# Embedding fields looked up by matmuls with whole tables, and K in larger transfers

**Trace summary.** One profiled execution on the slowest core, in us unless ns is written; L12 is line 12 of the kernel. 1 busy time (PEld: TensorE's weight loads), 2 busy tenths in 40 slices (PEclk: granted clock), 3 DMA queues, 4 the chain that ended last, 5 costly groups with the idle time before them and its releaser, 6 DMA issues.

```text
span 89.7 us, 1202 instructions; the slowest of 8 cores (81.3 to 89.7 us)
## 1 busy us (share of the span) xinstructions
PE 60.2 (67%) x246; PEld 28.6 (32%) x246; DVE 52.5 (59%) x82; ACT 51.5 (57%) x395; POOL 57.8 (64%) x78
## 2 busy tenths in 40 slices
PE   0000548307689997399788995999789897059691
PEld 0000333002425331145132352853222253057670
DVE  0000103050597751999999999339999999980010
ACT  5000111001111343989989999599999999993311
POOL 3578777662477582588898989928999999500000
PEclk9999999999999999965999999579999999985999
DMA  0988897998888878787887796000000000000000
GB/s 9 177 198 165 259 237 164 259 212 225 237 214 203 227 192 267 169 143 249 113 197 200 215 237 195 1 0 0 0 0 0 4 0 7 0 0 0 0 0 0
DMA packets 6555, 11.15 MB, mean 124 GB/s; under 512 B 1266, under 2 KB 1283, under 8 KB 6548
## 3 DMA queue, kind: packets, MB, share of 16 engines
q1 hardware_dynamic: 5524, 10.03, 42.8%
q0 software_dynamic: 1024, 1.05, 6.6%
HBM read 11.07 MB, written 0.00 MB: 123 GB/s over the span
## 4 chain that ended last, share of the span: by engine, by line
ACT 43%; PE 28%; DMA 17%; issue 7%; DVE 2%; SPq 2%; DVEq 0%; ACTq 0%
ACT prod L335 39%; DMA k_sb<-kmat_dram 17%; PE unit_ps L257 15%; PE h_ps L278 6%; PE turn_ps L244 3%; PE unit_ps L309 2%; ACT field_t L324 2%; PE unit_ps L299 1%; DVE prod L372 1%; SPq L182 1%; ACT z_t L324 1%; PE turn_ps L314 0%; SPq L173 0%; DVE h L396 0%; ACT h L355 0%
## 5 line engine op out<-in xcount | busy, mean ns | idle before, releaser
L372 DVE TENSOR_TENSOR prod<-unit_ps,rows 128x896 f32<-128x896 f32 (+6 forms) x40 | 39.6, 1004 | 27.2 <-issue 14.1
L257 PE MATMUL unit_ps<-k_sb,field_t 64*128 64x448 f32 (+6 forms) x160 | 43.3, 646 | 11.0 <-DMA k_sb<-kmat_dram 4.6
L335 ACT ACTIVATE prod<-prod 128x64 f32<-128x64 f32 x184 | 44.2, 245 | 0.3 <-issue 0.3
L195 POOL DMA_INDIRECT rows<-tbl_dram,idx x32 | 30.4, 951 | 12.8 <-issue 6.4
L335 ACT ACTIVATION_READ_ACCUMULATOR prod<-prod 128x1 f32 x184 | 35.2, 191 | 0.1
L257 PEld LDWEIGHTS unit_ps<-k_sb,field_t 64*128 64x128 f32 x160 | 16.0, 230 | 27.7 <-issue 14.1
L203 POOL TENSOR_TENSOR prod<-prod 128x256 f32<-128x256 f32 (+2 forms) x26 | 20.1, 785 | 5.1 <-DVE prod L372 4.3
L324 ACT COPY field_t<-turn_ps 128x128 f32<-128x128 f32 x16 | 4.1, 259 | 30.3 <-PE turn_ps L244 15.5
L387 DVE TENSOR_REDUCE z<-prod 128x10 f32<-128x160 f32 (+10 forms) x40 | 17.0, 443 | 0.0
L244 PE MATMUL turn_ps<-ident,rows 128*128 128x128 f32 x16 | 6.6, 414 | 10.7 <-DMA rows<-tbl_dram,idx 9.2
L278 PE MATMUL h_ps<-z_t,w_sb 128*128 128x128 f32 x32 | 6.1, 350 | 5.2 <-ACT z_t L324 5.2
(11 more groups left out here) (15 smaller groups left out, 6.8 us busy)
## 6 DMA issues: line engine op xcount, KB each, us to landing
k_sb<-kmat_dram SPq DMA_DIRECT2D x32, 256.0 KB
w_sb<-w_dram SPq DMA_DIRECT2D x4, 256.0 KB
w_pack<-w_dram SPq DMA_DIRECT2D x1, 514.0 KB
rows<-tbl_dram,idx POOLq DMA_INDIRECT x32, 3.7
cw_sb<-cw_dram SPq DMA_DIRECT2D x1, 34.0 KB
idx<-ids_dram SPq DMA_DIRECT2D x1, 16.0 KB, 2.0
ctx_sb<-ctx_in_dram SPq DMA_DIRECT2D x1, 8.0 KB
y_dram<-y_sb SPq DMA_DIRECT2D x1, 0.5 KB
```

Of the source, the lines that this page charges most:

```text
L195: nc.gpsimd.indirect_dma_start(out=rows[:, f, :], out_offset=None, in_=tables[f], in_offset=bass.IndirectOffsetOnAxis(ap=idx[:, f:f + 1], ...
L257: last = nc.tensor.matmul(unit_ps[:, u % UNIT_SLOTS, n, 0:(r1 - r0) * EMBED], field_t[half, k, :], k_sb[half, cols], start=True, stop=True)
L335: last = nc.scalar.activation(terms, terms, ACT.Copy, accum_out=z[:, col:col + 1])
L372: nc.vector.tensor_tensor(prod[:, u % PROD_SLOTS, :, 0:r1 - r0, :].rearrange("p h r j -> p h (r j)"), unit_ps[:, u % UNIT_SLOTS, :, 0:n], ...
```

**Timings so far.**

- time, median of 3 runs: 91.19 us (90.57 to 91.84)
- profiled execution: its time, span of its slowest core: 91.47 us, 89.7 us
- spans of its cores: 81.3 to 89.7 us
- busy: TensorE, VectorE, ScalarE, GpSimd: 60.2, 52.5, 51.5, 57.8 us
- gathers on GpSimd (32): 30.4 us, 951 ns each
- chain that ended last: ScalarE 43%, TensorE 28%, DMA 17%
- moved by DMA: 11.15 MB

**Computes.**

```python
# 32 tables of 1000 to 125000 rows x 64 f32; ids [1024, 32]; dense_ctx [1024, 16]
e = jnp.stack([tbl_0[ids[:, 0]], ..., tbl_31[ids[:, 31]]], axis=1)   # [1024, 32, 64]
ROW, COL = np.triu_indices(32, k=1)                                  # 496 pairs of fields
kp = jnp.einsum('bpj,ipj->bpi', e[:, ROW], kernel)                   # kernel [64, 496, 64]
z = jnp.sum(kp * e[:, COL], axis=-1)                                 # [1024, 496]
h = jnp.concatenate([z, dense_ctx], axis=1)
h = jnp.maximum(h @ W_top1 + b_top1, 0.0)                            # 512
h = jnp.maximum(h @ W_top2 + b_top2, 0.0)                            # 256
y = h @ W_top3                                                       # [1024, 1]
```

**Change tried.** The fields are reordered so that small tables stand at pairs 1, 3 and 5. These six fields are no longer gathered. Each pair of tables is loaded whole (1024 rows each, 1024 columns of SBUF in all); the ids are spread over the partitions by a matmul with a row of ones; VectorE compares them with the row numbers, which gives a matrix of ones and zeros; 16 matmuls pick the turned rows out of the tables; and a transpose turns them back for VectorE. The other 26 gathers have a memset or a fold between any two, and 10 of them wait for no unit. K, w1 and the tables come in pieces of 1024 columns (the first two and the last of K of 512), two under way. The blocks that were zero are left out of K: 37 units instead of 40, one of which ("inner") holds the products within the pairs. The context goes through the last block of z, and the bias of layer 1 through ScalarE's activation, instead of the matmuls that opened layer 1. ScalarE's shares of the sums are set anew, and TensorE gets matmuls with zeros at the start and while the last products are made.

```diff
+ORDER = [0, 1, 2, 4, 3, 5, 7, 9, 6, 8, 11, 18, 10, 12, 13, 14, 15, 16, 17, 19] + list(range(20, 32))
+assert sorted(ORDER) == list(range(FIELDS))
+LOOKED = [1, 3, 5]
+LOOK_BLOCKS = 8
+LOOK_ROWS = LOOK_BLOCKS * P
...
+WIDTH = [2 * k for k in range(PAIRS)]
+K_AT = [EMBED * k * (k - 1) for k in range(PAIRS + 1)]
+INNER, INNER_AT = "inner", K_AT[PAIRS]
+K_COLS = INNER_AT + EMBED * PAIRS // 2
+CTX_AT = FIELDS * (FIELDS - 1) // 2
...
-PIECE, FLIGHT = 512, 3
-K_PIECES = K_COLS // PIECE
-assert K_COLS == K_PIECES * PIECE
-STREAM = [("k", n) for n in range(K_PIECES - 6)]
-for _q in range(ZBLOCKS):
-    STREAM += [("w1", _q)] + [("k", n) for n in range(K_PIECES - 6 + 2 * _q, min(K_PIECES - 4 + 2 * _q, K_PIECES))]
+ORDER = [0, 1, 2, 4, 3, 5, 7, 9, 6, 8, 11, 18, 10, 12, 13, 14, 15, 16, 17, 19] + list(range(20, 32))
+assert sorted(ORDER) == list(range(FIELDS))
+LOOKED = [1, 3, 5]
+LOOK_BLOCKS = 8
+LOOK_ROWS = LOOK_BLOCKS * P
+WIDTH = [2 * k for k in range(PAIRS)]
+K_AT = [EMBED * k * (k - 1) for k in range(PAIRS + 1)]
+INNER, INNER_AT = "inner", K_AT[PAIRS]
+K_COLS = INNER_AT + EMBED * PAIRS // 2
+CTX_AT = FIELDS * (FIELDS - 1) // 2
+ZBLOCKS = (CTX_AT + CTX) // P
+assert CTX_AT + CTX == ZBLOCKS * P
+PIECE, FLIGHT = 1024, 2
...
+STREAM = []
+for _i in range(len(LOOKED)):
+    STREAM += [("table", _i), ("k", K_ORDER[_i])]
+STREAM += [("k", n) for n in K_ORDER[len(LOOKED):]] + [("w1", n) for n in range(W1_PIECES)]
...
+UNITS.insert(len(UNITS) + 1 - _n, (INNER, 0, BANK_BLOCKS))
...
+GATHER_FREE, GATHER_LEAD = 8, 5
+FOLD_BEHIND = 2
+IDLE = 3 * P
...
-    _share = (0 if _u < EARLY else 0.30 if _k < 5 else 0.50 if _k < 8 else 0.40 if _u < TWICE[0]
+    _share = (0 if _u < EARLY else 0.60 if _u < FIRST_UNIT[5] else 0.50 if _u < FIRST_UNIT[8] else 0.40 if _u < TWICE[0]
...
+    if _k in LOOKED:
+        IN_FRONT[FIRST_UNIT[_k]].append(("look", _k))
+        if _k == 1:
+            IN_FRONT[0] += [("pair", 0), ("warm", 2)]
+        IN_FRONT[FIRST_UNIT[_k] + 1].append(("back", _k))
+    elif _k - 1 in LOOKED:
+        IN_FRONT[FIRST_UNIT[_k - 1]].append(("pair", _k))
+    else:
+        IN_FRONT[FIRST_UNIT[_k] - TURN_LEAD[_k]].append(("pair", _k))
...
+Z_LAG = [23, 14]
...
+WARM_BEGIN = 1
+WARM_END = [2, 1, 1]
...
+                if kind == "table":
+                    sp.dma_start(look_table[:, 2 * n:2 * n + 2, :, :].rearrange("p f q j -> p (f q j)"),
+                                 tables[2 * LOOKED[n]]).then_inc(piece_loaded[at % FLIGHT], 16)
+                elif kind == "k":
+                    sp.dma_start(k_sb[:, K_CUTS[n]:K_CUTS[n + 1]],
+                                 kmat[:, K_CUTS[n]:K_CUTS[n + 1]]).then_inc(piece_loaded[at % FLIGHT], 16)
...
-            for f in range(2 * GATHER_LEAD):
-                gather(f)
-            for u in range(NUNITS):
-                k = UNITS[u][0] + GATHER_LEAD
-                if u in FIRST_UNIT and k < PAIRS:
-                    pool.wait_ge(unit_done, u + 1)
-                    gather(2 * k)
-                    gather(2 * k + 1)
-                if u in FOLDED:
-                    fold(u)
+            idles = 0
+            for f in range(2 * GATHER_FREE):
+                if f // 2 not in LOOKED:
+                    if f > 0:
+                        nc.gpsimd.memset(idle[:, :], 0.0).then_inc(idled, 1)
+                        idles += 1
+                        pool.wait_ge(idled, idles)
+                    gather(f)
+            for u in range(NUNITS + FOLD_BEHIND):
+                second = None
+                for k in range(GATHER_FREE, PAIRS):
+                    if u == FIRST_UNIT[k - GATHER_LEAD]:
+                        pool.wait_ge(unit_done, u + 1)
+                        gather(2 * k)
+                        second = 2 * k + 1
+                if u - FOLD_BEHIND in FOLDED:
+                    fold(u - FOLD_BEHIND)
+                elif second is not None:
+                    nc.gpsimd.memset(idle[:, :], 0.0).then_inc(idled, 1)
+                    idles += 1
+                    pool.wait_ge(idled, idles)
+                if second is not None:
+                    gather(second)
...
+            def spread_ids():
+                pe.wait_ge(ones_row_set, 1)
+                for n, cols in enumerate([slice(0, 2 * P), slice(2 * P, 2 * len(LOOKED) * P)]):
+                    pe.wait_ge(look_row_set, n + 1)
+                    nc.tensor.matmul(ids_ps[n], ones_row[:, :], look_row[:, cols],
+                                     start=True, stop=True).then_inc(ids_spread, 1)
+            def look_up(k):
+                i = LOOKED.index(k)
+                wait_pieces(("table", i))
+                pe.wait_ge(ones_found, 2 * i + 2)
+                if i > 0:
+                    pe.wait_ge(look_kept, i)
+                for q in range(LOOK_BLOCKS):
+                    for n in range(2):
+                        last = nc.tensor.matmul(look_ps[EMBED * n:EMBED * (n + 1), :], look_table[:, 2 * i + n, q, :],
+                                                ones[:, 2 * i + n, q, :], start=q == 0, stop=q == LOOK_BLOCKS - 1)
+                last.then_inc(looked, 1)
+            def turn_back(k):
+                pe.wait_ge(look_kept, LOOKED.index(k) + 1)
+                wait_turn_bank(("back", k))
+                nc.tensor.transpose(turn_bank, field_t[:, k, :], ident[:, :]).then_inc(turned, 1)
...
+            def make_inner(u):
+                wait_pieces(("k", K_PIECES - 1))
+                pe.wait_ge(prod_done, u - UNIT_SLOTS + 1)
+                for b in range(BANK_BLOCKS):
+                    for n in range(2):
+                        half = slice(EMBED * n, EMBED * (n + 1))
+                        cols = slice(b * EMBED, (b + 1) * EMBED)
+                        last = nc.tensor.matmul(unit_ps[:, u % UNIT_SLOTS, n, cols],
+                                                field_t[half, BANK_BLOCKS * n + b, :],
+                                                k_sb[half, INNER_AT + b * EMBED:INNER_AT + (b + 1) * EMBED],
+                                                start=True, stop=True)
+                last.then_inc(unit_done, 1)
...
+                if u == UNIT_SLOTS - 1:
+                    pe.wait_ge(ones_found, 2 * len(LOOKED))
...
-            def open_layer1():
-                pe.wait_ge(cw_loaded, 16)
-                pe.wait_ge(ctx_loaded, 16)
-                for m in range(H1 // P):
-                    nc.tensor.matmul(h1_ps[:, m, :], cw_sb[:, m * P:(m + 1) * P], ctx_sb[:, :],
-                                     start=m == 0, stop=False, skip_group_check=True)
...
+            def warm(times):
+                for n in range(times):
+                    nc.tensor.matmul(unit_ps[:, 0, 0, :], zeros[:, 0:P], zeros[:, :], start=True, stop=True)
+            pe.wait_ge(zeros_set, 1)
+            warm(WARM_BEGIN)
+            spread_ids()
...
+            for i, passes in enumerate(WARM_END):
+                pe.wait_ge(prod_done, NUNITS - len(WARM_END) + 1 + i)
+                for n in range(passes):
+                    nc.tensor.matmul(warm_ps, zeros[:, 0:P], zeros[:, :], start=True, stop=True)
...
+                if kind == "look":
+                    act.wait_ge(looked, LOOKED.index(n) + 1)
+                    nc.scalar.copy(field_t[:, n, :], look_ps).then_inc(look_kept, 1)
+                    return
...
+            act.wait_ge(look_ids_loaded, 16)
+            for cols in [slice(0, 2 * P), slice(2 * P, 2 * len(LOOKED) * P)]:
+                nc.scalar.copy(look_row[:, cols], look_idx[:, cols]).then_inc(look_row_set, 1)
...
+                if u in FIRST_UNIT[1:] and k - 1 in LOOKED:
+                    dve.wait_ge(kept, TURNS.index(("back", k - 1)) + 1)
...
+            def find_ones(n):
+                shape = [P, LOOK_BLOCKS, P]
+                dve.wait_ge(ids_spread, 1 if n < 2 else 2)
+                of_field = ids_ps[0][:, n * P:(n + 1) * P] if n < 2 else ids_ps[1][:, (n - 2) * P:(n - 1) * P]
+                nc.vector.tensor_tensor(ones[:, n, :, :], of_field.unsqueeze(1).to_broadcast(shape),
+                                        numbers[:, :].unsqueeze(2).to_broadcast(shape),
+                                        ALU.is_equal).then_inc(ones_found, 1)
...
+            for n in range(4):
+                find_ones(n)
             for u in range(NUNITS):
                 multiply(u)
+                if u == 0:
+                    for n in range(4, 2 * len(LOOKED)):
+                        find_ones(n)
```

More of the change, by code:

```diff
@@ L10, with k_piece @@
 PAIRS = FIELDS // 2
[L14 to L18, removed]
-PIECE, FLIGHT = 512, 3
-K_PIECES = K_COLS // PIECE
-assert K_COLS == K_PIECES * PIECE
-STREAM = [("k", n) for n in range(K_PIECES - 6)]
-for _q in range(ZBLOCKS):
-    STREAM += [("w1", _q)] + [("k", n) for n in range(K_PIECES - 6 + 2 * _q, min(K_PIECES - 4 + 2 * _q, K_PIECES))]
+ORDER = [0, 1, 2, 4, 3, 5, 7, 9, 6, 8, 11, 18, 10, 12, 13, 14, 15, 16, 17, 19] + list(range(20, 32))
[11 more added lines that the diff above has]
```

(155 more changed lines are left out.)

52 lines of the change are left out of this document (30 added, 22 removed).

**Forecast.** The prediction took VectorE and ScalarE as the bound after the ramp, so an earlier ramp counts. From 91.2 us it took 6 for the ramp, added 1 for DMA and GpSimd, took 0.5 for the end: 85.7 us, range 82.5 to 90.

**After the run.** Change in run time: -4.1%.

| | before | after |
|---|---|---|
| time, median (4 runs each) | 91.39 us (90.57 to 91.84) | 87.97 us (87.46 to 88.92) |
| profiled execution: its time, span of its slowest core | 91.47, 89.7 us | 88.23, 86.4 us |
| median span of the cores of die 0, of die 1 | 82.1, 87.7 us | 82.1, 85.0 us |
| busy: TensorE, VectorE, ScalarE, GpSimd | 60.2, 52.5, 51.5, 57.8 us | 67.0, 57.0, 53.7, 60.9 us |
| moved by DMA | 11.15 MB | 12.25 MB |

The ratio is 0.959, 95% interval 0.950 to 0.968: 3.4 us faster. One more execution of the changed kernel, at 90.47 us, is not in its median; with it the median would be 88.23 us. A median is of all executions listed, while a ratio is of those alone that were not in the chip's slower state, and is left out where hardly any were.

The account below looks back on a forecast made before the run.

Parts of the forecast that it names:

- What bounds the kernel: After the ramp, from 36.0 to 79.5 us, VectorE (busy 40.6 us of 43.5) and ScalarE (41.9) set the time.
- ScalarE's work as hardly changed: Sums on ScalarE: 186 instead of 184, so only how early the ramp hands units over counts.
- The ramp, 6 us forecast: Start of the kernel: pairs 1, 3 and 5 need no gather, so pair 5 starts 6 us earlier.
- The first unit of pair 5: In the ramp: starts near 20.5 us instead of 26.84 us.
- the look-ups: In the ramp: 16 matmuls at 0.47 us, 7.5 us in sequence or 3.8 if halves overlap; taken as 4.
- a search for ones: On VectorE: six at about 1.2 us each, 7 us in all, four before the first unit, in idle time.
- the gaps: In the ramp: a memset between gathers, which then start an estimated 1.7 us apart, from 3.0 us.
- 1 us taken off for the DMA and for GpSimd: 1.2 MB more DMA goes ahead of later pieces, and gathers hold GpSimd while folds are wanted: 1 us lost.
- The end, 0.5 us forecast: End of the kernel: about 0.5 us gained because the opening matmuls of layer 1 go.
- The strongest way to slower: Look-ups don't overlap, at 0.47 us a matmul: pair 5 near 32 us, kernel 96 us; slower at all: 0.10.

**Why the prediction was right in its range, and wrong in its sum.**

The main cause of the 3.4 us, as far as runs show it, is the end of the kernel: where the warming matmuls stand. The kernel before with only them exchanged (four of 512 columns while the last products are made, instead of three of 128 right ahead of the last turn of z) took 89.83 us beside 91.45; the changed kernel with the old ones back took 91.58 beside 91.45, so by the medians nothing of the gain was left. The exchange is worth 1.6 us by itself and all of the gain in the changed kernel. The rest is argued from one pair of traces: ScalarE's last sum ends 2.3 us earlier, 1.26 us of it from the ramp, and what follows that sum takes 5.9 instead of 6.8 us. The earlier sums bring nothing while the old end stands behind them, for it then takes 8.1 to 10.4 us.

- **What bounds the kernel: right, with an engine left out.** ScalarE and VectorE are full in the middle, before and after. But the prediction treated GpSimd as worth a fraction of a microsecond. On a core that starts in time its folds run one after the other from 42.8 to 70.3 us and lead the chain. And it took ScalarE's work as hardly changed, which holds for the number of sums (186 instead of 184) and not for their place: ScalarE is busy 6.18 instead of 4.04 us from 20.5 to 36.0 us, and from pair 5's start to its last sum takes 1.0 us less (53.4 instead of 54.5). That the one brings the other is likely, but no run tests it; nor does one test the zero blocks left out or the opening matmuls of layer 1.
- **The ramp, 6 us forecast: this step failed.** The first unit of pair 5 was expected at 20.5 us instead of 26.84. The first number was near, 21.87 us on a core of the undisturbed die: the look-ups took 3.4 and 2.0 us (4 forecast), a search for ones 1.2 us as forecast, gathers came 1.65 us apart (1.7), though pair 3 came at 17.3 instead of 15.5 us. The second was misread: 26.84 us was taken as the pace of gathers, but it holds a wait in which ScalarE got TensorE's signal 3.7 us late (20.45 instead of 16.7 us), a row of the timeline that the prediction leaves out. On an undisturbed core the kernel before starts pair 5 at 22.40 us. So the change moves the ramp by 0.5 us there, and by 1.26 us on the slowest core, where the late signal is still there after it (25.26 instead of 21.4 us).
- **What the late signals are.** They follow the gathers. Without the memsets between gathers the changed kernel took 94.98 us, with memsets of one column (gathers 1.33 us apart) 95.09, with those of 384 columns (1.65 us apart) 88.74, and with one more memset wherever two gathers of the ramp still touched they were gone on all eight cores. Through what path the gathers hold a signal back, and why on one die only, stays open. The Trainium skill (DMA: Bandwidth & Descriptors, SWDGE vs HWDGE vs iDMA) says that descriptors of a DMA issued from GpSimd are computed by software on its cores; no run here shows whether that is the path.
- **Look-ups and gaps only pay together.** All fields gathered without gaps took 94.79 us, look-ups without gaps 94.98, all gathered with gaps 99.31, and look-ups with gaps, the changed kernel, 87.97 and 88.74 in two measurements. Gaps stop most of the late signals and delay the rows; look-ups take six fields off the gathers' time. The prediction took the gaps only as a slower pace of the gathers, and they were worth 6 to 7 us.
- **1 us taken off for the DMA and for GpSimd: not needed here, and too small where the ramp does come early.** With the late signals gone altogether (pair 5 at 21.2 to 23.0 us on every core) the kernel took 87.72 us and not 85: the seven memsets that this needs take 3.0 us of GpSimd, whose last fold ends at 74.5 instead of 70.3 us, and TensorE ran at half clock in the last 9 us. No wait for K stands in the chain of the changed kernel's slowest core; on core 1 of the other die K's transfers lead the chain up to 17.1 us.
- **The end, 0.5 us forecast: mis-sized and for the wrong reason.** The exchange of the warming matmuls alone gave 1.6 us. The prediction named only the opening matmuls of layer 1. Behind ScalarE's last sum the changed kernel takes 5.9 us instead of 6.8, and 8.1 to 10.4 with the old warming matmuls. The clock shows in the same traces: the four matmuls of a block of z in layer 1 take 1.13 us at a granted clock of 1.00, 1.72 us at 0.61 and 2.05 us at 0.50. TensorE had waited 3.8 us ahead of those of 1.72 us, and 1.5 us ahead of those of 1.13. By the Trainium skill (TensorE: Matmul & The Clock Gate, "The HAM clock gate") TensorE runs at 1.2 GHz after idling and at 2.4 GHz when busy; the traces agree on the two levels, with 0.50 and 1.00 granted, and here on the wait ahead of the lower one.
- **The strongest way to slower** (look-ups that do not overlap, at 0.47 us a matmul) did not come: 16 of them took 3.4 us in the first look-up and 2.0 in the others.

The range of 82.5 to 90 us held 87.97, in part by luck. By the slowest core's traces the predicted 85.7 was 2.3 us too low: 4.7 us too much for the ramp (6 against 1.3), 1.0 too little for ScalarE between pair 5 and its last sum (nothing against 1.0), 0.4 too little for the end (0.5 against 0.9), and 1 us taken off that was not needed beside a ramp of 1.3. The three smaller errors hid half of the large one.

**What to carry to other kernels.**

Before a row is used as a baseline, compare it with the same row on a core of the other die: a start time that holds an unexplained wait belongs to no pace, and a change that goes after the pace will not get it back. Gathers issued by GpSimd without a pause can cost more than they take, on other engines, so try a pause of 0.7 us between them, together with something that makes fewer of them needed. At the end of a kernel, put warming matmuls into time in which TensorE waits anyway, not ahead of the last step, and look at the granted clock of every core, for they don't always hold it. Split a gain between two traces at a point that both kernels reach with the same work behind it: here the copy of a block of z gave 1.9 us to the end, and the last sum 0.9.

**What the runs showed of the hardware.**

- While indirect DMAs started 1.22 to 1.33 us apart, the cores of one die saw TensorE's signals up to 6 us late (16.9 instead of 10.9 us without memsets). In the run in which the gathers were all at least 1.65 us apart, no wait of that kind was left on eight cores. The other die showed none at either pace.
- Close gathers do not always bring such a wait. With all fields gathered and gaps, gathers alternate between 1.22 and 1.65 us apart from 27.9 us on; one core of the die with the late signals then has a wait of 4.9 us, two have waits of 0.6 and 1.3 us, and the fourth has none.
- A memset and a wait between two gathers does not help by itself: with a memset of 0.11 us the kernel took 95.09 us, as without any (94.98); with one of 0.43 us it took 88.74.
- Behind ScalarE's last sum the changed kernel takes 5.9 or 8.3 us by TensorE's clock. In its second profile core 5 had 1.00 granted from 78 to 84 us and core 7 0.65, and the eight matmuls of layer 2 took 3.75 us on core 7, where core 5 of the first profile has 2.08. The four warming matmuls don't always hold the clock.
